# A two-layer transformer in one launch: VectorE gets its own order of steps, and the norms of the second stream become two steps

**Profile.** The page is one execution under the profiler, slowest core; times in us unless marked ns, Lnnn a source line. Parts: engine busy times, 40 slices in busy tenths (PEclk is TensorE's granted clock), DMA queues, the critical chain, the costliest instruction groups (busy, mean ns, idle before and its releaser), DMA issues.

```text
span 3261.0 us, 49468 instructions
## 1 busy us (share of the span) xinstructions
PE 2908.3 (89%) x19424; PEld 2410.5 (74%) x19424; DVE 2193.9 (67%) x5558; ACT 1457.3 (45%) x2369; POOL 488.4 (15%) x246
## 2 busy tenths in 40 slices
PE   5899899998999999899998999989899998999967
PEld 4677777777777877777777777867778777777855
DVE  5366776766767666776766767676776766767665
ACT  3445444444445345454444445355453444444312
POOL 1111111111111011111011111011111011111000
PEclk8899999999999999999999999999999999999978
DMA  2000000000000000000000000000000000000000
GB/s 97 4 1 3 6 3 6 3 1 6 3 6 3 3 4 3 6 3 6 3 1 6 3 6 3 3 4 3 6 3 6 3 1 6 3 6 1 1 4 4
DMA packets 19399, 19.20 MB, mean 6 GB/s; under 512 B 1120, under 2 KB 17888, under 8 KB 19040
## 3 DMA queue, kind: packets, MB, share of 16 engines
q1 hardware_dynamic: 19168, 16.03, 1.5%
HBM read 11.84 MB, written 4.19 MB: 5 GB/s over the span
## 4 chain that ended last, share of the span: by engine, by line
PE 74%; DVE 13%; ACT 8%; issue 3%; POOL 2%; DMA 0%; SPq 0%; POOLq 0%; DVEq 0%; ACTq 0%
PE PS L477 27%; PE PS L557 14%; PE PS L722 11%; PE PS L543 6%; PE PS L577 4%; PE PS L529 3%; PE PS L567 2%; PE PS L641 2%; POOL prs L454 2%; DVE arena L1009 2%; PE PS L619 2%; ACT pT L758 2%; ACT arena L807 1%; ACT arena L754 1%; DVE arena L933 1%
## 5 line engine op out<-in xcount | busy, mean ns | idle before, releaser
L874 ACT ACTIVATE arena<-PS 128x512 f32<-128x512 f32 x400 | 238.2, 596 | 697.0 <-PE PS L477 696.5
L557 PEld LDWEIGHTS PS<-vx,pT 128*128 128x128 f32 x4096 | 498.0, 195 | 41.5 <-issue 21.6
L557 PE MATMUL PS<-vx,pT 128*128 128x65 f32 x4096 | 503.3, 277 | 5.5 <-DVE arena L949 3.3
L449 POOL TENSOR_TENSOR rn<-ss,half_neg 128x16 f32<-128x16 f32 x128 | 374.6, 2944 | 294.2 <-DVE ss L928 294.2
L722 PE MATMUL PS<-WF,arena 128*128 128x128 f32 x3200 | 414.4, 279 | 3.3 <-DVE xr L1162 1.7
L722 PEld LDWEIGHTS PS<-WF,arena 128*128 128x128 f32 x3200 | 384.4, 192 | 41.9 <-issue 29.6
L1141 DVE SCALAR_TENSOR_TENSOR arena<-arena,PS 128x512 f32<-128x512 f32 x400 | 274.9, 687 | 207.9 <-ACT arena L874 205.6
L477 PE MATMUL PS<-xTh,WH 128*128 128x512 f32 x864 | 392.4, 454 | 10.2 <-DVE arena L1141 6.3
L784 ACT ACTIVATE pT<-PS 128x1024 f32<-128x1024 f32 x256 | 258.3, 1021 | 320.1 <-PE PS L543 319.2
L454 POOL TENSOR_TENSOR prs<-parg,half_neg 128x8 f32<-128x8 f32 (+1 forms) x64 | 74.5, 1164 | 1994.6 <-DVE parg L1029 970.6
L1162 DVE SCALAR_TENSOR_TENSOR xr<-PS,comb,xr 128x128 f32<-128x128 f32 x1024 | 287.8, 343 | 109.7 <-PE PS L722 108.6
(11 more groups left out here) (146 smaller groups left out, 4438.3 us busy)
## 6 DMA issues: line engine op xcount, KB each, us to landing
xin<-in_x SPq DMA_DIRECT2D x32, 128.0 KB, 2.1
out_x<-xr SPq DMA_DIRECT2D x16, 256.0 KB, 2.3
arena<-in_wr SPq DMA_DIRECT2D x7, 512.0 KB, 5.9
WF<-in_wf SPq DMA_DIRECT2D x1, 2240.0 KB, 14.2
arena<-in_wr SPq DMA_DIRECT2D x2, 578.0 KB, 7.1
arena<-in_wr SPq DMA_DIRECT2D x1, 196.0 KB, 7.3
arena<-in_wr SPq DMA_DIRECT2D x1, 144.0 KB, 5.8
VEC<-in_vec SPq DMA_DIRECT2D x1, 128.0 KB, 2.9
```

The costliest lines, as they stand in the source:

```text
L449: pool.tensor_tensor(rn[:, t, heads], ss[:, t, heads], half_neg[:, 0:H], ALU.pow).then_inc(rn_ready.sem, 1)
L557: last = pe.matmul(bank(A_OUT)[:, c0:c0 + DH + 1], pT[:, g % 3, e, kc, qc * P:qc * P + P], vx[:, kc, 2 * j + e, :], start=(kc == 0), stop= ...
L874: act.activation(th[:, s % 2, :], bank(B_TWO), ACT.Tanh, scale=0.5).then_inc(m.th_ready.sem, 1)
```

**Starting point.**

| | value |
|---|---|
| median of 3 executions | 3252.65 us (3248.65 to 3260.65) |
| profiled execution, its own time | 3262.83 us |
| span of the profile | 3261.0 us |
| TensorE (PE) busy | 2908.3 us, 89% |
| VectorE (DVE) busy | 2193.9 us, 67% |
| ScalarE (ACT) busy | 1457.3 us, 45% |
| GpSimd (POOL) busy | 488.4 us, 15% |
| granted TensorE clock, mean | 0.944 |
| chain that ended last | PE 74%, DVE 13%, ACT 8%, issue 3%, POOL 2% |

**Reference program.**

```python
x = x + _L0_attn_ref(_layernorm(x), ...)  # 16 heads of 64, q and k normed per head, tanh clamp, softmax
x = x + _L0_ffn_ref(_layernorm(x), ...)   # a small attention (4 heads of 32), then 1 shared + 8 experts, top 2
x = x + _L1_attn_ref(_layernorm(x), ...)  # one head; theta = 0.5 + 0.2 sigmoid + 0.15 tanh + 0.1 relu of the scores
x = x + _L1_ffn_ref(_layernorm(x), ...)   # 8 experts of 2 x 256, top 2
```

```python
def _layernorm(x, axis=-1, eps=1e-05):
    m = jnp.mean(x, axis=axis, keepdims=True)
    v = jnp.var(x, axis=axis, keepdims=True)
    return (x - m) / jnp.sqrt(v + eps)
```

**Change tried.** Each engine gets a list of its own. TensorE's and ScalarE's lists hold their steps in the relative order of before. VectorE's list has another order, and GpSimd, whose parts are in a_norm, a_qk, l_turn_x and the four norms, follows VectorE's list. Each norm of the second stream becomes two steps: statistics (b_norm, f_norm, l_norm, l_norm2) and centring (b_centre, f_centre, l_centre, l_centre2). In VectorE's list m_down:1,7 stands between the two halves of b_norm and a_out:0 between those of l_norm; the other two norms have nothing between their halves. The arithmetic is the same.

```diff
+DVE_ORDER = """
+    a_qk:0,0,0 f_turn_x f_project f_scores:0 f_scores:1 a_scale:0,0,0 a_qk:0,0,1 a_qk:0,1,0 f_turn:0 a_qk:0,1,1
+    f_turn:1 f_scores:2 a_scale:0,0,1 f_scores:3 a_scale:0,1,0 f_values:0 f_turn:2 a_scale:0,1,1 f_turn:3
+    a_pairs:0,1,0 f_values:1 a_pairs:0,1,1 f_out f_norm f_centre m_turn_x:0 m_router:0 m_top_a:0 a_values:0
+    m_top_b:0 m_up:0,0 m_top_c:0 m_up:0,1 a_values:1 m_down:0,0 a_values:2 m_up:0,2 a_values:3 a_norm:1
+    m_down:0,1 m_up:0,3 m_down:0,2 a_centre:1 m_up:0,4 a_values:4 m_down:0,3 m_up:0,5 m_down:0,4 a_values:5
+    m_up:0,6 a_values:6 m_down:0,5 m_up:0,7 m_down:0,6 m_up:0,8 a_values:7 m_down:0,7 a_turn:1 a_turn_out:0
+    a_turn_out:1 m_down:0,8 l_norm a_out:0 l_centre l_turn_x a_qk:1,0,0 a_qk:1,0,1 a_scale:1,0,0 a_qk:1,1,0
+    a_qk:1,1,1 a_scale:1,0,1 l_project l_theta:0 l_theta:1 l_turn:0 a_scale:1,1,0 l_values:1 a_scale:1,1,1
+    a_pairs:1,1,0 a_pairs:1,1,1 l_out l_norm2 l_centre2 m_turn_x:1 a_values:8 m_router:1 m_top_a:1 m_up:1,0
+    m_top_b:1 a_values:9 m_up:1,1 a_norm:0+ m_top_c:1 m_up:1,2 a_values:10 m_down:1,0 m_up:1,3 a_values:11
...
+    a_turn:0+ a_turn_out:2 m_up:1,14 m_down:1,6 m_up:1,15 a_turn_out:3 a_out:1 b_norm+ m_down:1,7 b_centre+
 """
...
+class Order:
+    def __init__(self, text):
+        self.steady = [step_of(word) for word in text.split()]
+        self.first = with_weights([(ahead - 1, name, args) for ahead, name, args in self.steady if ahead > 0])
+        self.last_but_one = [step for step in self.steady if step[0] < 2]
+        self.last = [step for step in self.steady if step[0] == 0]
...
-        def passes(engine, steps):
-            run(FIRST, 0, steps)
+        def passes(text, steps):
+            order = Order(text)
+            run(order.first, 0, steps)
...
-            passes(pool, {
+            passes(DVE_ORDER, {
...
-            passes(pe, {
+            passes(PE_ORDER, {
...
-            passes(act, {
+            passes(ACT_ORDER, {
...
                 dve.tensor_scalar(parg[:, 1, :], mv[:, :, 1], LN_EPS, None, ALU.add).then_inc(b_pow_arg.sem, 1)
+
+            def b_centre(i):
                 dve.wait_ge(b_pow_done.sem, b_pow_done.at(i, 1))
                 centre(xn, xa, 0).then_inc(b_xn.sem, 1)
                 centre(xl, xa, 1)
...
-            def norm_xr(i, k):
+            def norm_xr(i):
                 moments(chain_b, i, mv, stats, xr, T, touch_b)
                 dve.tensor_scalar(parg[:, 0, :], mv[:, :, 1], LN_EPS, None, ALU.add).then_inc(b_pow_arg.sem, 1)
+
+            def centre_xr(i, k):
                 dve.wait_ge(b_pow_done.sem, b_pow_done.at(i, k + 1))
                 centre(xn, xr, 0).then_inc(b_xn.sem, 1)
...
-            passes(dve, dve_steps)
+            passes(DVE_ORDER, dve_steps)
```

More of the change, by code:

```diff
@@ L81 @@
 A_PIECES = 3
[L92 to L109, removed]
@@ new lines @@
+PE_ORDER = """
+    a_qk:0,0,0 a_qk:0,0,1 f_turn_x a_qk:0,1,0 f_project f_scores:0 f_scores:1 a_qk:0,1,1 f_turn:0 a_v:0 f_turn:1
+    f_scores:2 a_v:1 f_scores:3 f_values:0 a_pairs:0,0,0 f_turn:2 a_pairs:0,0,1 f_turn:3 a_pairs:0,1,0
+    f_values:1 a_pairs:0,1,1 f_out a_scores:0 a_scores:1 a_scores:2 m_turn_x:0 a_values:0 m_router:0 m_up:0,0
+    a_scores:3 a_values:1 m_up:0,1 a_scores:4 m_down:0,0 m_up:0,2 a_values:2 a_scores:5 a_values:3 m_down:0,1
+    a_scores:6 m_up:0,3 m_down:0,2 a_values:4 m_up:0,4 a_scores:7 m_down:0,3 m_up:0,5 a_values:5 m_down:0,4
+    m_up:0,6 a_values:6 m_down:0,5 m_up:0,7 m_down:0,6 m_up:0,8 a_values:7 m_down:0,7 a_turn:1 a_turn_out:0
+    a_turn_out:1 m_down:0,8 a_out:0 a_qk:1,0,0 l_turn_x a_qk:1,0,1 a_qk:1,1,0 l_project a_qk:1,1,1 l_scores:0
+    a_v:2 l_scores:1 a_v:3 a_pairs:1,0,0 a_pairs:1,0,1 l_turn:0 l_values:0 l_turn:1 a_pairs:1,1,0 l_values:1
+    a_pairs:1,1,1 l_out a_scores:8 a_scores:9 a_scores:10 m_turn_x:1 a_values:8 m_router:1 m_up:1,0 a_scores:11
+    a_values:9 m_up:1,1 a_scores:12 m_up:1,2 a_values:10 a_scores:13 m_down:1,0 m_up:1,3 a_values:11 m_up:1,4
+    a_scores:14 m_up:1,5 m_down:1,1 m_up:1,6 a_values:12 m_up:1,7 a_scores:15 m_down:1,2 m_up:1,8 a_values:13
+    m_up:1,9 m_down:1,3 m_up:1,10 m_down:1,4 m_up:1,11 a_values:14 m_up:1,12 m_down:1,5 m_up:1,13 a_values:15
+    m_up:1,14 a_turn:0+ a_turn_out:2 m_down:1,6 m_up:1,15 a_turn_out:3 a_out:1 m_down:1,7
@@ new lines @@
+"""
+ACT_ORDER = """
+    a_qk:0,0,0 a_qk:0,0,1 a_qk:0,1,0 f_project f_scores:0 f_scores:1 a_qk:0,1,1 f_turn:0 a_v:0 f_turn:1
+    f_scores:2 a_v:1 f_scores:3 a_pairs:0,0,0 f_turn:2 a_pairs:0,0,1 f_turn:3 f_norm a_scores:0 a_scores:1
+    a_scores:2 m_top_a:0 m_up:0,0 m_top_b:0 a_scores:3 m_up:0,1 a_scores:4 m_up:0,2 a_scores:5 a_scores:6
+    m_up:0,3 m_up:0,4 a_scores:7 m_up:0,5 m_up:0,6 a_values:6 m_up:0,7 m_up:0,8 a_turn_out:0 a_turn_out:1
+    a_qk:1,0,0 a_qk:1,0,1 a_qk:1,1,0 l_project a_qk:1,1,1 l_scores:0 a_v:2 l_scores:1 a_v:3 a_pairs:1,0,0
+    l_exp:0 a_pairs:1,0,1 l_exp:1 l_values:0 l_turn:1 l_values:1 a_scores:8 a_scores:9 a_scores:10 m_up:1,0
+    a_scores:11 m_top_b:1 m_up:1,1 a_scores:12 m_up:1,2 a_scores:13 m_up:1,3 m_up:1,4 a_scores:14 m_up:1,5
+    m_up:1,6 m_up:1,7 a_scores:15 m_up:1,8 m_up:1,9 m_up:1,10 m_up:1,11 a_values:14 m_up:1,12 m_up:1,13
+    m_up:1,14 a_turn_out:2 m_up:1,15 a_turn_out:3
@@ new lines @@
+"""
+DVE_ORDER = """
[4 more added lines that the diff above has]
+    m_down:0,1 m_up:0,3 m_down:0,2 a_centre:1 m_up:0,4 a_values:4 m_down:0,3 m_up:0,5 m_down:0,4 a_values:5
+    m_up:0,6 a_values:6 m_down:0,5 m_up:0,7 m_down:0,6 m_up:0,8 a_values:7 m_down:0,7 a_turn:1 a_turn_out:0
+    a_turn_out:1 m_down:0,8 l_norm a_out:0 l_centre l_turn_x a_qk:1,0,0 a_qk:1,0,1 a_scale:1,0,0 a_qk:1,1,0
+    a_qk:1,1,1 a_scale:1,0,1 l_project l_theta:0 l_theta:1 l_turn:0 a_scale:1,1,0 l_values:1 a_scale:1,1,1
+    a_pairs:1,1,0 a_pairs:1,1,1 l_out l_norm2 l_centre2 m_turn_x:1 a_values:8 m_router:1 m_top_a:1 m_up:1,0
+    m_top_b:1 a_values:9 m_up:1,1 a_norm:0+ m_top_c:1 m_up:1,2 a_values:10 m_down:1,0 m_up:1,3 a_values:11
+    m_up:1,4 m_up:1,5 m_down:1,1 m_up:1,6 a_values:12 m_up:1,7 m_down:1,2 m_up:1,8 m_up:1,9 a_values:13
+    m_down:1,3 m_up:1,10 m_down:1,4 m_up:1,11 m_up:1,12 a_centre:0+ m_down:1,5 a_values:14 m_up:1,13 a_values:15
+    a_turn:0+ a_turn_out:2 m_up:1,14 m_down:1,6 m_up:1,15 a_turn_out:3 a_out:1 b_norm+ m_down:1,7 b_centre+
@@ L117, in step_of @@
     return ahead, name, tuple(int(a) for a in args.split(",") if a)
-PASS = [step_of(text) for text in ORDER.split()]
-ALONE = [(i - 1, name, args) for i, name, args in PASS if i > 0]
 def with_weights(steps):
     out = [(0, "weights", (0,)), (0, "a_norm", (0,)), (0, "a_centre", (0,)), (0, "a_turn", (0,)), (0, "weights", (1,))]
-    for n, step in enumerate(steps):
+    for step in steps:
         out.append(step)
-        if n == 0:
+        if step[1:] == ("a_qk", (0, 0, 0)):
             out.append((0, "weights", (2,)))
@@ L134, in with_weights @@
     return out
-FIRST = with_weights(ALONE)
-LAST_BUT_ONE = [step for step in PASS if step[0] < 2]
-LAST = [step for step in PASS if step[0] == 0]
+class Order:
[4 more added lines that the diff above has]
+        self.last = [step for step in self.steady if step[0] == 0]
 CHAIN_A, CHAIN_X, CHAIN_B, CHAIN_N = 24, 4, 34, 2
@@ L390, in run @@
                     steps[name](i + offset, *args)
-        def passes(engine, steps):
-            run(FIRST, 0, steps)
+        def passes(text, steps):
+            order = Order(text)
+            run(order.first, 0, steps)
             for i in range(UNITS - 2):
-                run(PASS, i, steps)
-            run(LAST_BUT_ONE, UNITS - 2, steps)
-            run(LAST, UNITS - 1, steps)
+                run(order.steady, i, steps)
+            run(order.last_but_one, UNITS - 2, steps)
+            run(order.last, UNITS - 1, steps)
         block = ctx.enter_context(nc.Block())
@@ L1021, in f_norm, with f_centre @@
                 dve.tensor_scalar(parg[:, 0, :], ms[:, :], 1.0 / D, RMS1_EPS, ALU.mult, ALU.add).then_inc(b_pow_arg.sem, 1)
+            def f_centre(i):
                 dve.wait_ge(b_pow_done.sem, b_pow_done.at(i, 2))
@@ L1034, in l_norm @@
                 dve.wait_ge(m0.y_added.sem, m0.y_added.at(i, m0.experts))
-                norm_xr(i, 2)
+                norm_xr(i)
             def l_project(i):
@@ L1075, in l_norm2 @@
                 dve.wait_ge(l_x.sem, l_x.at(i, 1))
-                norm_xr(i, 3)
+                norm_xr(i)
             def experts_of(row):
@@ L1201, in _ @@
                 "a_values": a_values, "a_turn_out": a_turn_out, "a_out": a_out,
[L1202 to L1205, removed]
+                "b_norm": b_norm, "b_centre": b_centre, "f_turn_x": lambda i: split_xT(i, 0), "f_project": f_project, "f_scores": f_scores,
+                "f_turn": f_turn, "f_values": f_values, "f_out": f_out, "f_norm": f_norm, "f_centre": f_centre,
+                "l_norm": l_norm, "l_centre": lambda i: centre_xr(i, 2), "l_turn_x": lambda i: split_xT(i, 2), "l_project": l_project, "l_theta": l_theta_of,
```

(3 more changed lines are left out.)

**Estimate beforehand.** The prediction took TensorE (89% busy) to bound the kernel, gaining only where it waits for VectorE at the two seams: 2.1 + 1.0 + 1.35 - 1.2 = 3.25 us a pass, 49 us in 15 passes, giving 3204 us, range 3168 to 3238.

**After the run.** New time over old: 0.9833, so faster.

The changed kernel takes 3203.24 us (median of 4 executions, 3195.62 to 3205.49) against 3256.65 us of the kernel before on the same chip: a ratio of 0.9833, 95% interval 0.9803 to 0.9863. That is 53 us less.

A forecast was written before the change was run, and what follows sets the result against it.

The forecast's parts named there:

- The addition in the wait for the power: First seam: adding the last expert during the norm's 1.75 us wait releases TensorE about 2.1 us earlier a pass.
- The copy of fk ahead of the reduction: First seam: fk's copy no longer stands behind a waiting reduction; TensorE's whole wait, 1.0 us a pass, counted as gained.
- The scalings: First seam: later reductions go into gaps, so the scaling comes earlier; 21.6 us of waits, 1.35 us a pass, gained.
- The loss at the second seam: Second seam: both scalings stand behind the copy for l_turn:0, so k's transposes start about 1.2 us later a pass.
- The moves among the experts: Expert mixtures: VectorE's reordered steps there gain nothing that the author can see; no term in the sum.
- TensorE hardly waits among the experts: Expert mixtures: TensorE hardly waits inside them, so the change can gain only at the two seams; no size given.

**Why the prediction was right in its number and wrong in its sum.**

The main cause of the 53 us is the new order of VectorE's steps at the first seam (from a_out:1 to f_centre), where a pass of the second stream ends and the next begins. With that order alone, and the order of before everywhere else, the kernel took 3158.86 us, 0.9684 of the kernel before. The rest of the new order takes back 45 to 50 us (0.9833 against 0.9684): alone it made the kernel 0.7% slower, 3285 us, and added to the first seam's order it gives the 3203 us of the change. The forecast was 3204 us and 3203.24 came, but that is luck: of the 46 us of waits that it forecast for the 14 steady passes 6 came, and 51 us came from TensorE's busy time, at a clock that it did not hold.

**Where the time shows.** Over the 14 steady passes the change saves 56.9 us: 6.0 of TensorE's idle time (238.6 to 232.6) and 50.9 of its busy time (2510.8 to 2459.9, the same matmuls), at half clock (1.2 instead of 2.4 GHz) for 113 us instead of 239. The forecast counted net waits alone, 3.25 us a pass. Its sum of waits failed, and the clock, which is in no term, stands in its place. The waits in the 14 passes, term by term: 28 us less for the last expert's addition but 10 more for xT behind it, 14 less for fk, 11 less for the scalings of the first seam, 12 more at the second seam, 25 more among the experts.

**The addition in the wait for the power, 2.1 us a pass.** The prediction lets VectorE add the last expert while it waits for GpSimd's power of the norm, so that TensorE gets xn earlier. At its place TensorE does go on 2.2 us earlier. But with this step alone the time did not move (0.9997, 0.9985 to 1.0009): TensorE then waited 2.2 us a pass for xT, the transposed xn, whose copy stood behind two reductions of the other stream on VectorE. The term did not ask what stands next on VectorE behind the wait that it ends; in the changed kernel a wait of 0.9 us a pass for xT is left (0.2 before). Without this step the first seam's order still gave 0.9770, so it is not the cause of the 53 us. Added to that order it is worth about 28 us (interval 12 to 44); in the changed kernel, undoing it cost 3 us by the ratios, within the interval (7 us between the medians as they stand).

**The copy of fk ahead of the reduction, 1.0 us a pass.** The prediction takes this whole wait away, since the copy of fk (the keys that f_project makes) no longer stands behind a reduction. Right: f_project got 1.05 us shorter and the wait for fk, 15.4 us before, has gone from the trace.

**The scalings, 1.35 us a pass.** The prediction has VectorE scale q and k of the first stream earlier at the first seam, and counts all of TensorE's wait for it. Right in kind, mis-sized: f_turn:3, where TensorE waited, got 0.75 us shorter. The waits for the scalings at this seam fell from 16.7 us in 14 passes to 6.1, and did not end.

**The loss at the second seam, 1.2 us a pass.** At the second seam, the layer-1 attention between the two mixtures, one scaling no longer runs ahead of the copy for l_turn:0. Right in kind, a little less in size: with both scalings behind that copy the transposes of k begin later; this is 12.3 us of waits in 14 passes, 0.9 a pass.

**The moves among the experts, of which the prediction says that they gain nothing that its author can see.** They do not gain, they cost: 24.6 us of new waits in 14 passes, 1.8 a pass. Before, the normalisation of a piece of the first stream's attention values (a_values:5) came ahead of the addition of an expert (m_down:0,4); after, it comes behind, and TensorE's next values wait for it. VectorE before (timeline):

```profile
1606.19 0.43 DVE L949 TENSOR_TENSOR arena<-PS,rd_a 128x256 f32<-128x256 f32 x1
1606.92 1.13 DVE L1162 SCALAR_TENSOR_TENSOR xr<-PS,comb,xr 128x128 f32<-128x128 f32 x4 [0.30 <-PE PS L722]
```

and TensorE's next values, without a wait:

```profile
1608.11 1.89 PE L557 MATMUL PS<-vx,pT 128*128 128x65 f32 x16
```

VectorE in the changed kernel:

```profile
1574.30 1.13 DVE L1195 SCALAR_TENSOR_TENSOR xr<-PS,comb,xr 128x128 f32<-128x128 f32 x4 [1.26 <-PE PS L749]
1575.34 0.17 DVE L975 RECIPROCAL rd_a<-PS 128x4 f32<-128x4 f32 x1
1575.54 0.42 DVE L976 TENSOR_TENSOR arena<-PS,rd_a 128x256 f32<-128x256 f32 x1
```

and TensorE:

```profile
1575.26 0.40 PE L504 MATMUL PS<-xTl,WH 128*128 128x512 f32 x1
1576.12 1.97 PE L584 MATMUL PS<-vx,pT 128*128 128x65 f32 x16 [0.46 <-DVE arena L976]
```

VectorE idles 1.26 us for the expert's product, then adds for 1.13 us, and only then normalises values that TensorE had finished before that product; TensorE idles until the normalisation ends. The prediction put these moves at nothing because TensorE hardly waits among the experts; that step failed: no wait in the old order does not mean that a new order makes none.

**The clock.** Of the kernels run, those with the whole new order at the first seam stood at half clock for 113 to 130 us of 14 passes, with the addition inside the norm or behind it, with the new rest or the old one; those with the old first seam for 208 to 256 us; the one that has the addition inside the norm and only puts xT and fk ahead of two reductions, for 178. So the first seam's order turns the clock. That shorter waits do it is not the whole of it: the kernel with the addition alone moved into the norm had 9.5 us less idle time and more time at half clock (256 us), and the changed kernel with the long wait put back kept the clock (130 us). Which waits decide, and whether waits alone do, is left open.

**What to carry to other kernels.**

A wait that one step ends is worth what the next wait behind it allows: before counting it, go on along the list of the engine that is waited for and see what it does between that step and the next thing that the bottleneck needs. When each engine may have its own order, put what the bottleneck needs next ahead of work for which there is slack, and do it everywhere: here VectorE put about 0.7 us (24.6 us over 37 waits) in TensorE's way at places that had shown no wait. And where a clock can fall, compare busy time and idle time of the same instructions before crediting a gain to waits.

**What was not expected of the hardware.**

The same wait does not always bring the same clock. At the second seam TensorE waits 1.38 us for xn in both kernels. Before (timeline of TensorE):

```profile
1459.88 0.66 PE L595 MATMUL PS<-ident,xn 128*128 128x128 f32 x4 [1.38 <-DVE xn L967]
1460.37 2.35 PE L557 MATMUL PS<-vx,pT 128*128 128x65 f32 x16
...
1466.47 0.63 PE L477 MATMUL PS<-xTh,WH 128*128 128x512 f32 x1
```

and after:

```profile
1435.59 0.66 PE L622 MATMUL PS<-ident,xn 128*128 128x128 f32 x4 [1.38 <-DVE xn L994]
1436.09 1.90 PE L584 MATMUL PS<-vx,pT 128*128 128x65 f32 x16
...
1439.92 0.39 PE L504 MATMUL PS<-xTh,WH 128*128 128x512 f32 x1
```

Before, the router and the first expert (m_router:1 and m_up:1,0) run at half clock, a matmul of 512 columns taking 0.63 us, in every one of the 14 passes; after, in this pass, it takes 0.39 us. Over 14 passes the two steps take 3.7 us instead of 5.4 in the mean: 2.9 us in nine passes, 5.4 in four, 3.8 in one.

Nor do the waits of the 87 us ahead decide alone. In the kernel with the new order at the first seam alone, whose second seam has the order of before, nine of the 14 passes go from a_scores:0 to a_values:8, 87 us of TensorE's work up to this place, like seven passes of the kernel before: every matmul starts at the same time within 0.1 us. The seven then fell to half clock for 6.8 us, and the nine stayed at full clock. What else sets the clock there is left open.
